# Twelve fully dense tables, bf16 turns in the prologue, and counts that lead each group of sums, in an embedding-bag kernel

## The chip, the cores and the metric

The kernel runs on one core of one Trainium2 chip. The metric is the device time of one execution in microseconds; before the change its median is 611.51 us over 3 runs (611.51 to 611.92).

## What is computed

16 tables of 12500 rows of 64 f32 values; 512 samples, each with a bag of 20 indices per table. Each bag is averaged, the 16 averages of a sample are joined to 1024 values, and a small network follows.

```python
pooled = jax.vmap(lambda w, i: w[i].mean(axis=1), in_axes=(0, 1), out_axes=1)(emb, idx)  # emb [16, 12500, 64], idx [512, 16, 20]
cat = pooled.reshape(512, -1)          # [512, 1024]
h = jax.nn.relu(cat @ W0 + b0)         # [512, 512]
h = jax.nn.relu(h @ W1 + b1)           # [512, 256]
out = h @ W2 + b2                      # [512, 1]
```

## The kernel before

Bags are averaged in two ways. For tables 12 to 15, and for the second half of the samples of table 11, GpSimd **gathers** the rows: one indirect DMA (L300) brings 128 rows, twenty of them fill a slot for 128 bags of a table, and VectorE sums a slot with one reduce (L456). There are four slots; slot g is reused once sum g is done. That is 18 slots (NG) and 360 gathers. `slot_sums_in(u)` (L92) says behind which half u VectorE takes which sum.

The other 11.5 tables are **dense**: a table is read whole, and the average is a matmul of counts with the table. A table has two halves of samples (hb 0 and 1), so there are NH = 23 halves, u = 2t + hb. In each half, for the 43 groups of three bags on each side, TensorE makes **counts** from one-hot comparisons (`count`, L652): a row index v is split as v = q x CH + h with CH = 98, onehot_q (L402) and onehot_h (L400) are made by VectorE with is_equal, onehot_h is weighed by ScalarE (L535, three bags share one int32 as three bytes), and 86 matmuls of 60 partitions on two row groups make the counts in PSUM: nine steps, three to a burst, on three pairs of banks (BANKS = 3). ScalarE (L553) and VectorE (L411) evict them to counts[hb] as int32, whose bytes are fp8 values. Then 98 matmuls **hi/mid** (L697) and 98 **lo** (L707) sum the table (split in three bf16 parts: hi, mid, lo) over its 98 row blocks into ps_sum[hb]; they come in seven pieces k of 14. ScalarE copies hi and mid (L542, L545), VectorE subtracts rest and lo (L381, L386); this is `split(t, k)`. A piece of the table comes by one DMA of SyncE (L249), three pieces in flight.

The order is written out by hand, and each engine works its queue in order. TensorE, in half u, sums half u and makes the counts of half u + 1 in three bursts between the groups (L715 to L729): hi/mid(0), burst 0, lo(0), hi/mid(1, 2, 3), burst 1, lo(1, 2, 3), hi/mid(4), burst 2, lo(4), hi/mid(5, 6), lo(5, 6). VectorE and ScalarE evict burst by burst with splits between: in a half with hb = 0 the splits 4, 5 and 6 of its table, with hb = 1 splits 0 to 3 of the next. After burst 2 come VectorE's one-hots for half u + 2 and ScalarE's weighing, then the splits 2 and 3 (hb = 1), the sums of slots and keep_sum (L421). `split` may write piece k only when lo(k) of the table before is done (piece_used).

**Prologue.** idx_in holds all indices with samples on the partitions. For the counts they must lie with (bag of three, index) on the partitions. 24 steps on VectorE (L341) and ScalarE (L518) spread them into an f32 tensor multiplied by a 0/1 residue, and f32 matmuls with a choosing matrix (`turn_indices`, L635) turn them: part 0 (tables 0, 1: 16 matmuls) and parts 1 and 2 (40 each). `find_qh` (L353) then makes q and h. index_h of all three parts releases half 0 (L684). The spread tensor lies in counts[1].

**End.** After the last half: turn_bags(0), the first layer's part for the dense tables (40 matmuls, L766), turn_bags(1), the split bags of table 11 (L756), the rest of the first layer, the second (L794) and the third (L800). W0 is loaded (L269 to L272) over counts that are no longer needed.

Of the kernel before, what the change touches and what calls it, by code (L numbers as in the profile page):

```python
# [20 lines left out]
ALU = mybir.AluOpType  # L21
ACT = mybir.ActivationFunctionType
AX = mybir.AxisListType
F32 = mybir.dt.float32
# [5 lines left out]
P = 128  # L30
# [3 lines left out]
def embedding_bags_mlp(nc, r_idx, emb, W0, b0, W1, b1, W2, b2, out):  # L34
# [8 lines left out]
    NH = 2 * TD - 1  # L43
    C = (T - TD) // 2
    BH0 = B // 2
# [13 lines left out]
    BH = F * X  # L59
    BS = 5  # L60
    STEPS = -(-Y // BS)
# [8 lines left out]
    assert J < 32 and F * J <= 60 and BS * CH <= 512 and BH <= 512 and BH >= BH0 and 5 * 2 * YP <= 512  # L70
    assert (TD - 1) * V + CH * P <= T * V and V * T < 2 ** 24 
    assert STEPS == 3 * BANKS and NP == 7
    R6_DVE = 4
# [6 lines left out]
    MUL6, SHIFT6 = 10923, 16  # L80
    assert all(b // R6 == b * MUL6 >> SHIFT6 for b in range(BH0)) and R6 == 6
# [10 lines left out]
    def slot_sums_in(u):  # L92
        return [g for g in range(NG) if min(-(-(29 * g + 16) // 22), NH) == u]

    with ExitStack() as ctx:
# [6 lines left out]
        def sem(name):  # L102
# [22 lines left out]
        dense_sum = sb("dense_sum", [P, TD // 2 * 2 * BH], F32)  # L125
# [5 lines left out]
        identity = sb("identity", [P, P], F32)  # L131

        idx_in = sb("idx_in", [P, BT, T * J], I32)
# [3 lines left out]
        bag_no = sb("bag_no", [P, 3, BT], I32)  # L137
        bag_f = sb("bag_f", [P, 2, BT], F32)
        residue = sb("residue", [P, BT, R6], F32)
        y_no = sb("y_no", [P, YP], F32)  # L140
        n_no = sb("n_no", [P, P], F32)
        choose_y = sb("choose_y", [P, BT, YP], F32)
# [9 lines left out]
        NS = BT * TD * P  # L152
        spread = counts[1][:].rearrange("p h x -> p (h x)").bitcast(F32)[:, 0:NS].rearrange(
            "p (n t c) -> p n t c", n=BT, t=TD)
# [4 lines left out]
        assert NS <= X * CH and 2 * NI <= TU * 2 * BH  # L159
# [36 lines left out]
        choice_made = sem("choice_made")  # L196
# [39 lines left out]
        def _(sp):  # L236

            for tables, arrived in ((slice(TD * J, T * J), gather_idx_landed), (slice(0, TD * J), idx_landed)):
                sp.dma_start(idx_in[:, :, tables],
                             r_idx.rearrange("(n p) t j -> p n (t j)", p=P)[:, :, tables]).then_inc(arrived, 16)  # L240
# [37 lines left out]
        def _(pool):  # L278
            nc.gpsimd.iota(bag_no[:, 0, :].rearrange("p (h n) -> p h n", h=2), [[0, 2], [P, BT // 2]], base=0,
                           channel_multiplier=1).then_inc(numbers_made, 1)  # L280
            nc.gpsimd.iota(part_no[:, 0:1], [[0, 1]], base=0, channel_multiplier=1).then_inc(numbers_made, 1)
            nc.gpsimd.iota(y_no[:], [[1, YP]], base=0, channel_multiplier=0,
                           allow_small_or_imprecise_dtypes=True).then_inc(numbers_made, 1)
            nc.gpsimd.iota(n_no[:], [[1, P]], base=0, channel_multiplier=0,
                           allow_small_or_imprecise_dtypes=True).then_inc(numbers_made, 1)
            for g in range(2):
                nc.gpsimd.memset(spread[:, :, :, 64 * g + F * J:64 * g + 64], 0.0).then_inc(pads_zeroed, 1)
            nc.gpsimd.memset(identity[:], 0.0).then_inc(zeroed, 1)
            pool.wait_ge(zeroed, 1)
# [16 lines left out]
        def _(dve):  # L306

            dve.wait_ge(numbers_made, 4)
            nc.vector.tensor_scalar(bag_no[:, 1, :], bag_no[:, 0, :], float(MUL6), None, ALU.mult).then_inc(dve_step, 1)
            dve.wait_ge(dve_step, 1)  # L310
            nc.vector.tensor_scalar(bag_no[:, 2, :], bag_no[:, 1, :], SHIFT6, None,
                                    ALU.logical_shift_right).then_inc(dve_step, 1)
            dve.wait_ge(dve_step, 2)
            nc.vector.tensor_copy(bag_f[:, 0, :], bag_no[:, 2, :]).then_inc(dve_step, 1)
            nc.vector.scalar_tensor_tensor(out=bag_f[:, 1, :], in0=bag_no[:, 2, :], scalar=float(-R6),
                                           in1=bag_no[:, 0, :], op0=ALU.mult, op1=ALU.add).then_inc(dve_step, 1)
            dve.wait_ge(dve_step, 4)
            for r in range(R6):
                nc.vector.tensor_scalar(residue[:, :, r], bag_f[:, 1, :], float(r), None,
# [504 lines left out]
```

## Time and profile before

| what | value |
|---|---|
| median of 3 runs | 611.51 us |
| the profiled execution | 614.21 us |
| span of its trace (first to last instruction) | 612.4 us |
| TensorE busy | 551.7 us (90%) |
| VectorE / ScalarE / GpSimd busy | 446.1 / 406.6 / 472.7 us |

The profile is one execution. PE is TensorE's matmuls, PEld its weight loads (which overlap them), DVE VectorE, ACT ScalarE, POOL GpSimd. A long busy time is not yet a bound: it has to be seen what each engine waited for, and at which place of the span.

### The profile page before, as it was taken

To read this page: it belongs to the slowest core of one execution; us is meant where nothing else is said; L and a number is where in the kernel's file an instruction comes from. 1 tells how busy PE (TensorE), PEld (TensorE's weight loads), DVE (VectorE), ACT (ScalarE), POOL (GpSimd) and SP (SyncE) were. 2 spreads that over 40 slices of the span, in tenths; PEclk is the share of its full clock that TensorE was granted. 3 is DMA by queue.
4 is the path that set the end of the run, shared out by engine and by line. 5 is a ranking of instruction groups with operands and counts; after the bars stand their busy time and mean duration, and the time that the engine had idled before them with its cause. 6 is when DMAs were issued, how large, how long until landed. Compare 5 with 4: busy or idle time off the path is not lost.

```text
span 612.4 us, 16380 instructions
## 1 busy us (share of the span) xinstructions
PE 551.7 (90%) x6686; PEld 425.3 (69%) x6686; DVE 446.1 (73%) x444; ACT 406.6 (66%) x511; POOL 472.7 (77%) x372
## 2 busy tenths in 40 slices
PE   3859999999999999999999995999795999969658
PEld 3747777777787877787778874778674778745223
DVE  5885689699799798897997956997782898451020
ACT  3765788788789697887886873886682797520002
POOL 6887888888788888887887887888887888777710
PEclk9999999999999999999999996999988899979969
DMA  6231424343323334242332332333331243651100
GB/s 184 51 107 28 138 56 123 92 108 108 86 77 107 81 81 137 77 127 71 101 109 81 79 107 58 105 107 84 79 105 28 78 110 115 158 116 26 27 8 1
DMA packets 27371, 53.94 MB, mean 88 GB/s; under 512 B 8787, under 2 KB 9811, under 8 KB 27348
## 3 DMA queue, kind: packets, MB, share of 16 engines
q1 hardware_dynamic: 15828, 41.82, 21.9%
q0 software_dynamic: 11520, 11.82, 10.1%
q8 instruction: 13, 0.21, 0.1%
q14 instruction: 10, 0.08, 0.1%
HBM read 53.61 MB, written 0.00 MB: 88 GB/s over the span
## 4 chain that ended last, share of the span: by engine, by line
POOL 46%; PE 19%; DVE 16%; issue 14%; ACT 3%; DMA 1%; POOLq 0%; SPq 0%; DVEq 0%; ACTq 0%
POOL rows L300 46%; PE ps_sum L697 9%; PE ps_sum L707 4%; DVE rest L381 3%; DVE onehot_h L400 3%; DVE counts L411 3%; DVE onehot_q L402 2%; PE ps_count L665 2%; PE ps_count L766 2%; ACT onehot_h L535 2%; DVE lo L386 1%; PE ps_sum L794 1%; DVE counts L341 1%; DVE bag_rows L456 1%; DMA idx_in<-in_r_idx 1%
## 5 line engine op out<-in xcount | busy, mean ns | idle before, releaser
L300 POOL DMA_INDIRECT rows<-in_L_rec_emb,idx_rows x360 | 471.1, 1309 | 111.2 <-issue 109.1
L697 PE MATMUL ps_sum<-counts,hi_mid 128*128 128x258 fp8e3 x2254 | 286.6, 282 | 13.0 <-DVE index_h L369 7.4
L697 PEld LDWEIGHTS ps_sum<-counts,hi_mid 128*128 128x128 bf16 x2254 | 212.5, 98 | 80.0 <-issue 33.4
L553 ACT ACTIVATE counts<-ps_count 128x490 int32<-128x490 f32 (+1 forms) x276 | 158.2, 686 | 51.1 <-PE ps_count L665 44.9
L707 PE MATMUL ps_sum<-counts,lo 128*64 128x258 fp8e3 x2254 | 157.1, 289 | 0.0
L707 PEld LDWEIGHTS ps_sum<-counts,lo 128*64 128x64 bf16 x2254 | 123.3, 112 | 18.8 <-issue 6.1
L411 DVE CAST counts<-ps_count 128x490 int32<-128x490 f32 x138 | 83.1, 646 | 55.8 <-PE ps_count L665 50.3
L545 ACT ACTIVATE hi_mid<-rest 128x896 bf16<-128x896 bf16 x84 | 80.3, 956 | 54.3 <-DVE rest L381 54.1
L535 ACT ACTIVATE onehot_h<-onehot_h,worth 128x4312 bf16<-128x4312 bf16 x23 | 89.5, 3889 | 29.7 <-DVE onehot_h L400 29.7
L386 DVE TENSOR_TENSOR lo<-rest 128x896 bf16<-128x896 f32 x84 | 91.7, 1092 | 2.9
L381 DVE TENSOR_TENSOR rest<-values 128x896 f32<-128x896 f32 x84 | 91.1, 1084 | 0.7
L665 PE MATMUL ps_count<-onehot_h,onehot_q 60*128 60x98 bf16 x1978 | 62.3, 212 | 22.7 <-DVE counts L411 18.5
L542 ACT ACTIVATE hi_mid<-values 128x896 bf16<-128x896 bf16 x84 | 80.6, 960 | 0.0
L665 PEld LDWEIGHTS ps_count<-onehot_h,onehot_q 60*128 60x128 bf16 x1978 | 50.6, 98 | 39.9 <-DVE counts L411 18.5
L402 DVE TENSOR_TENSOR onehot_q<-number,index_q 128x5632 bf16<-128x5632 bf16 x23 | 70.9, 3083 | 0.0
L456 DVE TENSOR_REDUCE bag_rows<-rows 128x64 f32<-128x1280 f32 x16 | 38.2, 2386 | 39.8 <-DMA rows<-in_L_rec_emb,idx_rows 39.8
L400 DVE TENSOR_TENSOR onehot_h<-number,index_h 128x4312 bf16<-128x4312 bf16 x23 | 54.8, 2383 | 0.1
L626 ACT ACTIVATE hi_mid<-ps_count,bias 128x512 f32<-128x512 f32 x4 | 2.8, 688 | 42.7 <-PE ps_count L766 42.7
L456 DVE TENSOR_REDUCE split_rows<-rows 128x64 f32<-128x1280 f32 x2 | 4.6, 2318 | 33.2 <-DMA rows<-in_L_rec_emb,idx_rows 33.2
L766 PE MATMUL ps_count<-dense_sum,counts 128*128 128x512 f32 x48 | 21.4, 592 | 0.0
L642 PE MATMUL ps_count<-choose_y,counts 128*128 128x44 f32 x80 | 17.5, 421 | 0.0
L642 PEld LDWEIGHTS ps_count<-choose_y,counts 128*128 128x128 f32 x80 | 17.3, 332 | 0.1
(50 smaller groups left out, 92.3 us busy)
## 6 DMA issues: line engine op xcount, KB each, us to landing
values<-in_L_rec_emb SPq DMA_DIRECT2D x84, 448.0 KB, 4.2
rows<-in_L_rec_emb,idx_rows POOLq DMA_INDIRECT x360
counts<-in_L_rec_W SPq DMA_DIRECT2D x2, 768.0 KB, 10.0
w<-in_L_rec_W SPq DMA_DIRECT2D x1, 512.0 KB
counts<-in_L_rec_W SPq DMA_DIRECT2D x1, 512.0 KB, 13.4
idx_in<-in_r_idx SPq DMA_DIRECT2D x1, 480.0 KB, 3.8
idx_in<-in_r_idx SPq DMA_DIRECT2D x1, 160.0 KB, 2.5
bias<-in_L_rec_b SPq DMA_DIRECT2D x1, 2.0 KB
```

Of the source, the lines that this page charges most:

```text
L300: nc.gpsimd.indirect_dma_start(rows[:, g % SLOTS, j, :], None, emb_rows, bass.IndirectOffsetOnAxis(ap=idx_rows[:, t - TG0, n, j:j + 1].bit ...
L381: nc.vector.tensor_tensor(rest[:, k % 2, :], values[:, k % 3, :], values_hi[k % 3], ALU.subtract).then_inc(rest_made, 1)
L386: nc.vector.tensor_tensor(lo[:, k, :], rest[:, k % 2, :], rest_hi[k % 2], ALU.subtract).then_inc(lo_made, 1)
L402: nc.vector.tensor_tensor(onehot_q[:], all_numbers(P), of(index_q, P), ALU.is_equal).then_inc(onehot_q_made, 1)
L411: nc.vector.tensor_copy(counts[hb][:, :, 2 * s * BS + 1:2 * (s * BS + n):2], count_bank(t, hb, s)[1][:, 0:n * CH].rearrange("p (y h) -> p ...
L535: nc.scalar.activation(onehot_h[:], onehot_h[:], ACT.Copy, scale=worth[:, 0:1]).then_inc(onehot_h_weighed, 1)
L542: nc.scalar.activation(hi_mid[:, k, :, 0, :], values_hi[k % 3].rearrange("p (c d) -> p c d", d=D), ACT.Copy).then_inc(hi_made, 1)
L545: nc.scalar.activation(hi_mid[:, k, :, 1, :], rest_hi[k % 2].rearrange("p (c d) -> p c d", d=D), ACT.Copy).then_inc(mid_made, 1)
L553: last = nc.scalar.activation(counts[hb][:, :, 2 * s * BS + g:2 * (s * BS + n) - 1 + g:2], count_bank(t, hb, s)[g][:, 0:n * CH].rearrange( ...
L665: last = nc.tensor.matmul(count_bank(t, hb, s)[g][:, yy * CH:(yy + 1) * CH], onehot_q[64 * g:64 * g + F * J, (s * BS + yy) // 2, :, (s * B ...
L697: nc.tensor.matmul(ps_sum[hb][:, 0:BH], hi_mid[:, k, c, :, :].rearrange("p a d -> p (a d)"), count_bytes[hb][:, k * PC + c, 0:F, :], start ...
L707: last = nc.tensor.matmul(ps_sum[hb][odd * D:(odd + 1) * D, 0:BH], lo[:, k, c * D:(c + 1) * D], count_bytes[hb][:, k * PC + c, 0:F, :], st ...
```

## The change

- NH goes from 23 to 24: the second half of table 11 is dense as well, and its two gathered slots (XB) and the code for them go. 320 gathers in 16 slots remain. The sums of slots stand behind other halves.
- Within a half there are three groups: a burst of counts, then the hi/mid sums of its pieces, then their lo sums; pieces (0, 1), (2, 3), (4, 5, 6).
- VectorE compares onehot_h for half u + 2 before its evictions of burst 2 and onehot_q after them.
- The dense indices are loaded by themselves, with six samples on each partition, 64 partitions for each half; the halves overlap. They are spread as two bf16 tensors (the low seven bits, and the rest), with two subtractions on VectorE and two copies on ScalarE per part, and turned with two bf16 matmuls per table against one constant matrix. Parts 1 and 2 are spread and turned behind the first counts.
- The first one-hots are made and weighed in two pieces (six of 22 pairs, and the rest).
- A half has 258 columns and there are 512 samples, so the second half starts at sample 254; its keep_sum waits for the one before.
- The W0 load waits for the first half of table 11.

```diff
-    NH = 2 * TD - 1
+    NH = 2 * TD
...
-        return [g for g in range(NG) if min(-(-(29 * g + 16) // 22), NH) == u]
+        return [g for g in range(NG) if min(-(-(66 * g + 22) // 41), NH) == u]
...
+            bags = r_idx.rearrange("b t j -> b (t j)")
+            sp.dma_start(idx_in[:], bags[:, TG0 * J:T * J].rearrange("(n p) c -> p n c", p=P)).then_inc(gather_idx_landed, 16)
+            for h in range(2):
+                sp.dma_start(idx_y[64 * h:64 * h + 64, :, :],
+                             bags[h * (B - SHARED):h * (B - SHARED) + SHARED, 0:TD * J].rearrange("(y r) c -> y r c", r=R6)
+                             ).then_inc(idx_landed, 16)
...
-            for n in range(BT):
-                for r in range(R6_DVE):
-                    c = 64 * (r // F) + J * (r % F)
-                    nc.vector.tensor_scalar(spread[:, n, :, c:c + J],
-                                            idx_in[:, n, 0:TD * J].rearrange("p (t j) -> p t j", t=TD),
-                                            residue[:, n, r:r + 1], None, ALU.mult).then_inc(spread_made, 1)
+            def spread_indices(i):
+                t0, t1, _ = INDEX_PARTS[i]
+                c = slice(t0 * J, t1 * J)
+                nc.vector.tensor_scalar(idx_low[:, :, c], idx_y[:, :, c], 2 ** LOW - 1, None,
+                                        ALU.bitwise_and).then_inc(low_made, 1)
+                dve.wait_ge(low_made, i + 1)
+                for g in range(2):
+                    nc.vector.tensor_tensor(
+                        spread[:, 0, t0:t1, 64 * g:64 * g + F * J].rearrange("p t (f j) -> p f t j", f=F),
+                        idx_y[:, F * g:F * g + F, c].rearrange("p f (t j) -> p f t j", j=J),
+                        idx_low[:, F * g:F * g + F, c].rearrange("p f (t j) -> p f t j", j=J),
+                        ALU.subtract).then_inc(spread_made, 1)
...
+            def first_one_hots():
+                compare(onehot_h, index_h, CH, 0, 0, 0, FIRST).then_inc(first_onehot_h_made, 1)
+                compare(onehot_q, index_q, P, 0, 0, 0, FIRST).then_inc(first_onehot_q_made, 1)
+                compare(onehot_h, index_h, CH, 0, 0, FIRST, YP // 2).then_inc(onehot_h_made, 1)
+                compare(onehot_q, index_q, P, 0, 0, FIRST, YP // 2).then_inc(onehot_q_made, 1)
...
-            one_hots(0, 0)
+            first_one_hots()
             for t in range(TD + 2, T):
                 gather_indices(t)
...
+            for i in (1, 2):
+                spread_indices(i)
             split(0, 0)
             for s in range(STEPS):
                 keep(0, 0, s)
-            one_hots(0, 1)
+            one_hot_h(0, 1)
+            one_hot_q(0, 1)
...
+                if comparing:
+                    one_hot_h((u + 2) // 2, (u + 2) % 2)
                 keep_burst(2)
                 if comparing:
-                    one_hots((u + 2) // 2, (u + 2) % 2)
+                    one_hot_q((u + 2) // 2, (u + 2) % 2)
...
                 for t in range(t0, t1):
                     at = (t - t0) * 2 * YP
-                    for n in range(BT):
-                        hb, i = n // (BT // 2), n % (BT // 2)
-                        last = nc.tensor.matmul(bank[:, at + hb * YP:at + (hb + 1) * YP], spread[:, n, t, :],
-                                                choose_y[:, n, :], start=(i == 0), stop=(i == BT // 2 - 1))
+                    for k in range(2):
+                        last = nc.tensor.matmul(bank[:, at:at + 2 * YP].rearrange("p (h y) -> p h y", h=2), spread[:, k, t, :],
+                                                chosen, start=(k == 0), stop=(k == 1))
...
-                sum_hi_mid(0)
-                count_burst(0)
-                sum_lo(0)
-                for k in (1, 2, 3):
-                    sum_hi_mid(k)
-                count_burst(1)
-                for k in (1, 2, 3):
-                    sum_lo(k)
-                sum_hi_mid(4)
-                count_burst(2)
-                sum_lo(4)
-                for k in (5, 6):
-                    sum_hi_mid(k)
-                for k in (5, 6):
-                    sum_lo(k)
+                for b, pieces in enumerate(((0, 1), (2, 3), (4, 5, 6))):
+                    count_burst(b)
+                    for k in pieces:
+                        sum_hi_mid(k)
+                    for k in pieces:
+                        sum_lo(k)
...
+            turn_indices(1)
             turn_indices(2)
```

## Rows read from the trace of the kernel before

**Rows 1.** The page: shares of the chain by engine; the costliest group.

```profile
POOL 46%; PE 19%; DVE 16%; issue 14%; ACT 3%; DMA 1%; POOLq 0%; SPq 0%; DVEq 0%; ACTq 0%
...
L300 POOL DMA_INDIRECT rows<-in_L_rec_emb,idx_rows x360 | 471.1, 1309 | 111.2 <-issue 109.1
```

**Rows 2.** Timeline: start us, length us, what, [idle before, releaser]; the last gather and sum.

```profile
583.76 0.94 POOL L300 DMA_INDIRECT rows<-in_L_rec_emb,idx_rows  x1 [0.30 <-issue]
...
586.14 2.29 DVE L456 TENSOR_REDUCE split_rows<-rows 128x64 f32<-128x1280 f32 x1 [22.05 <-DMA rows<-in_L_rec_emb,idx_rows]
```

**Rows 3.** The page's groups: the count matmuls, with what their idle waited for.

```profile
L665 PE MATMUL ps_count<-onehot_h,onehot_q 60*128 60x98 bf16 x1978 | 62.3, 212 | 22.7 <-DVE counts L411 18.5
```

**Rows 4.** Timeline of TensorE at the end.

```profile
557.21 17.33 PE L766 MATMUL ps_count<-dense_sum,counts 128*128 128x512 f32 x40
...
589.18 5.39 PE L766 MATMUL ps_count<-gathered_sum,counts 128*128 128x512 f32 x8
```

**Rows 5.** Timeline of TensorE from half 2 into half 3.

```profile
88.37 1.82 PE L697 MATMUL ps_sum<-counts,hi_mid 128*128 128x258 fp8e3 x14
...
91.86 5.15 PE L697 MATMUL ps_sum<-counts,hi_mid 128*128 128x258 fp8e3 x42
96.94 0.86 PE L665 MATMUL ps_count<-onehot_h,onehot_q 60*128 60x98 bf16 x30
97.73 2.66 PE L707 MATMUL ps_sum<-counts,lo 128*64 128x258 fp8e3 x42
100.33 1.84 PE L697 MATMUL ps_sum<-counts,hi_mid 128*128 128x258 fp8e3 x14
102.10 0.78 PE L665 MATMUL ps_count<-onehot_h,onehot_q 60*128 60x98 bf16 x26
102.81 1.02 PE L707 MATMUL ps_sum<-counts,lo 128*64 128x258 fp8e3 x14
103.76 3.50 PE L697 MATMUL ps_sum<-counts,hi_mid 128*128 128x258 fp8e3 x28
107.18 1.84 PE L707 MATMUL ps_sum<-counts,lo 128*64 128x258 fp8e3 x28
108.95 1.84 PE L697 MATMUL ps_sum<-counts,hi_mid 128*128 128x258 fp8e3 x14
111.40 0.87 PE L665 MATMUL ps_count<-onehot_h,onehot_q 60*128 60x98 bf16 x30 [0.61 <-ACT onehot_h L535]
```

**Rows 6.** Timeline of GpSimd: a gather beside onehot_q's comparison.

```profile
128.35 2.70 POOL L300 DMA_INDIRECT rows<-in_L_rec_emb,idx_rows  x1 [0.30 <-issue]
```

**Rows 7.** Timeline of the prologue, up to half 0.

```profile
5.09 4.80 DVE L341 TENSOR_SCALAR counts<-idx_in,residue 128x240 f32<-128x240 int32 x16 [1.24 <-DMA idx_in<-in_r_idx]
...
10.04 3.61 PE L642 MATMUL ps_sum<-choose_y,counts 128*128 128x44 f32 x16 [10.04 <-DVE counts L341]
...
14.79 2.40 DVE L400 TENSOR_TENSOR onehot_h<-number,index_h 128x4312 bf16<-128x4312 bf16 x1
...
22.76 7.02 ACT L553 ACTIVATE counts<-ps_count 128x490 int32<-128x490 f32 x12
...
29.32 2.38 DVE L400 TENSOR_TENSOR onehot_h<-number,index_h 128x4312 bf16<-128x4312 bf16 x1
...
44.92 3.17 PE L697 MATMUL ps_sum<-counts,hi_mid 128*128 128x258 fp8e3 x14 [7.36 <-DVE index_h L369]
```

**Rows 8.** The page's groups: evictions, weighing, a subtraction of split, onehot_q.

```profile
L411 DVE CAST counts<-ps_count 128x490 int32<-128x490 f32 x138 | 83.1, 646 | 55.8 <-PE ps_count L665 50.3
...
L535 ACT ACTIVATE onehot_h<-onehot_h,worth 128x4312 bf16<-128x4312 bf16 x23 | 89.5, 3889 | 29.7 <-DVE onehot_h L400 29.7
...
L381 DVE TENSOR_TENSOR rest<-values 128x896 f32<-128x896 f32 x84 | 91.1, 1084 | 0.7
...
L402 DVE TENSOR_TENSOR onehot_q<-number,index_q 128x5632 bf16<-128x5632 bf16 x23 | 70.9, 3083 | 0.0
```

**Rows 9.** Timeline of TensorE: counts after a long idle.

```profile
443.27 1.41 PE L665 MATMUL ps_count<-onehot_h,onehot_q 60*128 60x98 bf16 x30 [3.29 <-DVE counts L411]
```

More of the change, by code:

```diff
@@ L79, in embedding_bags_mlp @@
     R6 = 2 * F
-    MUL6, SHIFT6 = 10923, 16
-    assert all(b // R6 == b * MUL6 >> SHIFT6 for b in range(BH0)) and R6 == 6
+    LOW = 7
+    YC = (0, (HALF_AT[1] - (B - SHARED)) // R6 + 64)
+    assert B - SHARED >= 0 and (HALF_AT[1] - (B - SHARED)) % R6 == 0 and YC[1] + Y == P and V <= 2 ** (LOW + 8)
     emb_rows = emb.rearrange("t v d -> (t v) d")
@@ L306, in _ @@
         def _(dve):
[L308 to L319, printed above, removed]
-                                        ALU.is_equal).then_inc(choice_made, 1)
-            for n in range(BT):
-                nc.vector.tensor_scalar(choose_y[:, n, :], y_no[:], bag_f[:, 0, n:n + 1], None,
-                                        ALU.is_equal).then_inc(choice_made, 1)
             def gather_indices(t):
                 nc.vector.tensor_scalar(idx_rows[:, t - TG0, :, :],
-                                        idx_in[:, :, t * J:(t + 1) * J], float(t * V), None,
+                                        idx_in[:, :, (t - TG0) * J:(t - TG0 + 1) * J], float(t * V), None,
                                         ALU.add).then_inc(gather_idx_made, 1)
@@ L417, in keep_sum @@
                 dve.wait_ge(part_kept, 2 * t + hb + 1)
-                at = (2 * (t - TU * upper) + hb) * BH
+                if hb == 1:
+                    dve.wait_ge(half_kept, 2 * t + hb + 2)
+                at = (t - TU * upper) * B + HALF_AT[hb]
                 where = slice(D * upper, D * upper + D)
-                dst = dense_sum[where, bass.ds(at, BH)] if not isinstance(t, int) else dense_sum[where, at:at + BH]
+                dst = dense_sum[where, at:at + BH]
                 nc.vector.scalar_tensor_tensor(out=dst.rearrange("p (x f) -> p f x", f=F),
@@ L512, in _, with spread_low @@
             numbers(0, P // 2)
-            act.wait_ge(idx_landed, 16)
-            act.wait_ge(choice_made, R6 + BT)
-            for n in range(BT):
-                for r in range(R6_DVE, R6):
-                    c = 64 * (r // F) + J * (r % F)
-                    nc.scalar.activation(spread[:, n, :, c:c + J],
-                                         idx_in[:, n, 0:TD * J].rearrange("p (t j) -> p t j", t=TD), ACT.Copy,
-                                         scale=residue[:, n, r:r + 1]).then_inc(spread_made, 1)
+            def spread_low(i):
+                t0, t1, _ = INDEX_PARTS[i]
+                act.wait_ge(low_made, i + 1)
+                for g in range(2):
+                    nc.scalar.activation(
+                        spread[:, 1, t0:t1, 64 * g:64 * g + F * J].rearrange("p t (f j) -> p f t j", f=F),
+                        idx_low[:, F * g:F * g + F, t0 * J:t1 * J].rearrange("p f (t j) -> p f t j", j=J),
+                        ACT.Copy).then_inc(spread_made, 1)
+            spread_low(0)
             numbers(P // 2, P)
@@ L569, in _ @@
             act.wait_ge(worth_made, 1)
-            weigh(0, 0)
+            act.wait_ge(first_onehot_h_made, 1)
+            nc.scalar.activation(onehot_h[:, 0:FIRST, :, :], onehot_h[:, 0:FIRST, :, :], ACT.Copy,
+                                 scale=worth[:, 0:1]).then_inc(first_onehot_h_weighed, 1)
+            act.wait_ge(onehot_h_made, 1)
+            nc.scalar.activation(onehot_h[:, FIRST:, :, :], onehot_h[:, FIRST:, :, :], ACT.Copy,
+                                 scale=worth[:, 0:1]).then_inc(onehot_h_weighed, 1)
+            for i in (1, 2):
+                spread_low(i)
             split(0, 0)
```

117 lines of the change are left out of this document (60 added, 57 removed).

## The prediction

> **What bounds the kernel now.** I read the chain that ended last first, then the group of the gathers and the last of them, then who TensorE waits for, then TensorE's part of the timeline. The chain lies for 46% on GpSimd and for only 19% on TensorE. The 360 gathers take 1309 ns each and 109.1 us of issue gaps: 471.1 + 109.1 = 580.2 us [rows 1], from some 4 us until the last one starts at 583.76 [rows 2]. TensorE is held back by them twice. Its count matmuls waited 18.5 us for VectorE's evictions [rows 3], which stood behind sums of gathered rows that had not landed. At the end, 40 first-layer matmuls start at 557.21 and take 17.3, some 1.0 of turning follows, and the next layer work starts only at 589.18 [rows 4]. Two resources are close together: the gathers (first), and TensorE, whose half of a table takes 20.6 us (88.37 to 108.95) without an idle inside [rows 5].
>
> **Gathers: 360 to 320.** Table 11 becomes fully dense (XB from 2 to 0). An unhindered gather takes 0.94 us and 0.30 of issue, 1.24 together [rows 2]. What the mean has above this, 471.1 - 360 x 0.94 = 132.7 us [rows 1], comes from VectorE: a gather beside a one-hot comparison takes 2.70 [rows 6]. So it goes with VectorE's work and not with the number of gathers. New GpSimd time: 320 x 1.24 = 397, + 132.7, + 3.5 for one more pair of comparisons (two gathers longer by 1.76), + about 2 for new subtractions in the prologue (below): 535. From about 4 that ends at 539; landing takes 2.4 (583.76 to the row sum at 586.14) and the sum 2.3 [rows 2], so the last gathered bags are ready at 543.7.
>
> On these subtractions the Trainium skill (SBUF — State Buffer, the paragraphs on the engine ports) says that a VectorE instruction with two SBUF inputs can keep GpSimd out for its whole length. The 2.70 us gather [rows 6] agrees; by the rule the six subtractions cost the gathers too, by none of it the sum would end 2 us earlier, and neither is near the path below.
>
> **Start.** Now: idx_in is used from 5.09, the spreading ends before 10.04, sixteen f32 turns take 3.61, the first comparison starts at 14.79, ScalarE's evictions of the first counts at 22.76, the comparison for half 1 at 29.32, and half 0 at 44.92, released by index_h [rows 7]. After: the dense indices arrive as 2 x 368 KB (two DMAs to 64 partitions each, 256 bags read twice) instead of 480 KB. No row has this transfer; its extra lies between 0 and under 4 us (a second transfer like the first). I take 1.5, since only 257 KB are added: 6.6. Then one AND of 240 elements (0.3) and two subtractions of 120 (0.25 each), between the 240-element step of 0.38 and the 896-element one of 1.08 [rows 7, 8]; ScalarE's two copies lie beside them: 7.6. Four bf16 matmuls 0.5, and find_qh 1.1 as now (10.04 + 3.61 to 14.79): comparisons start at 9.25, 5.5 earlier. VectorE then does 5.5 of comparisons in four pieces, 0.25 of gather indices, twice 1.4 of spreading (parts 1 and 2, formerly ahead of the first turn) and split(0,0) 2.1: until 19.9. ScalarE's weighing in two pieces, two spread_low and split also end at 19.85, so the evictions start 2.9 earlier than 22.76. Counting six of 22 pairs early gives nothing more: the third step waits for the first eviction. From the comparison for half 1 on VectorE's order is as before, and the later turns (20 bf16 matmuls in place of 80 f32) lie beside it. Half 0 starts at 44.92 - 2.9 = 42.0; bounds 40.5 and 44.5.
>
> **One more half.** Half 23 counts nothing beside it. The W0 load, formerly behind half 21, waits for half 22's end and has the 18.1 us of half 23 to land in: nothing, but beyond that each us is on the path.
>
> **The order inside a half** [rows 5]. From start to start, 14 hi/mid take 1.77, 28 3.42, 42 5.08: 1.66 per 14 and 0.11 once per group. 14 lo take 0.95, 28 1.77, 42 2.60: again 0.83 and 0.11. 30 counts take 0.79, 26 0.71. A half has eleven groups now and nine after: counts 0.79, hi/mid(28) 3.42, lo(28) 1.77; these again; counts 0.71, hi/mid(42) 5.08, lo(42) 2.60. Sum 20.35, with the loop's branch 20.4: 0.2 less than 20.6. Two switches, counts to hi/mid and lo to counts, are in no row. I bound each by 0 and 0.25 (none or two of the usual 0.11) and take 0.11, which all four measured kinds cost.
>
> The leading hi/mid group gave the one-hots 1.77 of cover, and this goes: TensorE now stands at the half's head until they are weighed, with the whole half queued behind. At 111.40 they are late by 0.61 beyond the cover [rows 5], so 2.4 after the half's start. But one_hot_h moves ahead of VectorE's last two evictions. I walk it with a split at 2.1, three pairs of evictions at 1.25, 1.25 and 1.0, one_hot_h 2.3, one_hot_q 3.0, weighing 3.8, a row sum 2.4 [rows 2, 8]. The third burst is counted at 12.7 and seen at 12.9; one_hot_h ends 15.2, the delayed evictions 16.2, one_hot_q 19.3, the weighing 19.1. The half ends at 20.4, so 1.1 are left, and the evictions hold up nobody. In odd halves (hb 1) splits 2 and 3 follow and VectorE comes free at 3.7 of the next half; its first evictions are done by 5.0, and the second burst wants their banks at 6.0 (now at 8.6, 88.37 to 96.94). With a row sum there it comes free at 5.9: the burst stalls 0.6, and the next one-hots end 0.1 late. That is 0.75 for each sum in an odd half, by the new formula u = 1, 3, 7, 9, 11, 17, 19: 5.3 us. Sums in even halves vanish in the odd half's wait for piece_used (lo(0) is done at 5.15). The rows are there: a slot of 20 gathers takes 32 us (20 x 1.61 [rows 1]), the sums now stand 1.61 halves (33 us) apart instead of 1.32 (27 us), some 30 us behind the landings. So the 18.5 [rows 3] go. The new wait of odd halves for half_kept is for VectorE's own previous step: nothing.
>
> **Sum.** Start 42.0; half 0 20.4 + 2.2 at the low clock (fourteen hi/mid 3.17 busy instead of 1.84 [rows 7, 5], counts 1.41 instead of 0.87 [rows 9, 5], 0.3 for the matmuls after them); 22 halves x 20.4 = 448.8; stalls 5.3; half 23 18.1 (20.35 less 2.29 of counts). The halves end at 536.8. Tail: turn 1.0, first layer 17.3, turn 1.0 [rows 4] to 556, 12 us behind the gathers' 543.7, which so leave the end. From 589.18 to the end 23.2 pass now, of which eight matmuls after the idle took 5.39 instead of 8 x 0.43 [rows 4]: 21.3 stay. Span 577.4, against 612.4. The run with this profile took 614.21 and the median is 611.51, the span less 0.9: **576.5 us**.
>
> **Rivals.**
> A. VectorE holds up every half by some 0.6 (the idle at 111.40 [rows 5]). For it: the cover is gone, and evictions 3.5, three splits 6.4, comparisons 5.3, a row sum 2.4 and keep_sum 0.4 make 18.0 of 20.4 us, with four splits 20.1. Against: the 1.1 above. 22 x 0.6 = 13: 590.
> B. The early one_hot_h does not help, and each half pays the whole 2.4 of 111.40. 22 x 2.4 = 53: 629, slower than before; it decides from 35/22 = 1.6 us per half. Against: that lateness came from splits 5 and 6 and a row sum, 6.6 us, ahead of the evictions.
> C. The 138 switches (six in 23 halves) to and from counts cost nothing, 15 less, and the stalls too, 5.3 less. But after 543.7 a turn and 21.3 follow, so it stops near 567.
> D. The clock falls at the seven stalls: after an idle of 3.29 thirty counts took 1.41 [rows 9]. 7 x 2.2 = 15: 592. Against: after 0.61 they took 0.87, as elsewhere [rows 5].
> The skill (TensorE: Matmul & The Clock Gate, "A second HAM failure mode") tells of a clock that goes back and forth with short idles between groups; the row after 0.61 does not show it.
> E. The gathers stay at the end, if the comparisons, now apart, each hit more of them: one more gather longer by half of 1.76 in 24 halves is 21 us, over the 12 in hand: 543.7 + 21 + 1 + 23.2, so 588.
>
> **How the numbers follow.** Forecast 0.62 (571 to 583: start, stalls, half of the switches' bounds), A 0.15, B 0.03, C 0.11, D 0.04, E 0.04, about as before 0.01. The range runs from C to A: 567 to 590. Some 0.2% is what can be told from no change. Faster 0.96, same 0.01, slower 0.03 (B).
>
> **What would show it.** Right: half 0 starts at 41 to 43; halves are 20.3 to 20.5 apart, some 21.1; TensorE has no idle over 1 us after half 0; the last gather starts before 540 and the second turn does not wait. Wrong: an idle ahead of the leading counts in every half (A, B); group starts other than 0.11 beyond the matmuls after counts or lo (C); 1.41 counts in mid-course (D); a last row sum after 556 (E).

## The result and the profile after

The changed kernel takes **603.41 us** (median of 4 runs, 602.64 to 603.91) against 611.71: ratio 0.985 (95% interval 0.981 to 0.989). So the gain is 1.5%, where 5.7% were forecast, and 603.4 lies above the range of 567 to 590. The profiled run has a span of 602.1 us.

First the page of the changed kernel: the chain by engine, and the groups of the gathers and the count matmuls, which answer to [rows 1] and [rows 3].

```profile
POOL 58%; issue 15%; PE 14%; DVE 9%; DMA 2%; ACT 1%; POOLq 0%; SPq 0%; DVEq 0%
...
L306 POOL DMA_INDIRECT rows<-in_L_rec_emb,idx_rows x320 | 472.5, 1477 | 98.7 <-issue 96.9
...
L691 PE MATMUL ps_count<-onehot_h,onehot_q 60*128 60x98 bf16 x2064 | 64.7, 210 | 39.6 <-DVE counts L415 20.9
```

There are forty gathers fewer, and yet they take 472.5 us where 360 took 471.1: the mean rose from 1309 to 1477 ns. The chain lies on GpSimd even more than before (58% after 46%). TensorE still waits 20.9 us for VectorE's evictions (18.5 before).

TensorE itself does what was worked out. Its timeline over half 1, the start of half 2, and the second burst there (answers to [rows 5]):

```profile
65.68 0.87 PE L691 MATMUL ps_count<-onehot_h,onehot_q 60*128 60x98 bf16 x30
66.49 3.50 PE L723 MATMUL ps_sum<-counts,hi_mid 128*128 128x258 fp8e3 x28
69.91 1.83 PE L733 MATMUL ps_sum<-counts,lo 128*64 128x258 fp8e3 x28
71.68 0.86 PE L691 MATMUL ps_count<-onehot_h,onehot_q 60*128 60x98 bf16 x30
...
77.66 0.77 PE L691 MATMUL ps_count<-onehot_h,onehot_q 60*128 60x98 bf16 x26
78.37 5.15 PE L723 MATMUL ps_sum<-counts,hi_mid 128*128 128x258 fp8e3 x42
83.45 2.67 PE L733 MATMUL ps_sum<-counts,lo 128*64 128x258 fp8e3 x42
86.14 0.88 PE L691 MATMUL ps_count<-onehot_h,onehot_q 60*128 60x98 bf16 x30
...
92.64 1.00 PE L691 MATMUL ps_count<-onehot_h,onehot_q 60*128 60x98 bf16 x30 [0.42 <-DVE counts L415]
```

A half takes 20.46 us (65.68 to 86.14), without an idle ahead of its leading counts. Thirty counts take 0.81 or 0.79 to the next group, 28 lo 1.77 to the counts: both switches that no row had shown cost the 0.11 of the others. The half with a row sum behind it stalls by 0.42 in its second burst. TensorE loses its time at two other places: in half 21, and in front of the second turn at the end. With the sum of gathered rows that each of them waited for:

```profile
490.33 2.29 DVE L466 TENSOR_REDUCE bag_rows<-rows 128x64 f32<-128x1280 f32 x1 [11.06 <-DMA rows<-in_L_rec_emb,idx_rows]
494.00 1.41 PE L691 MATMUL ps_count<-onehot_h,onehot_q 60*128 60x98 bf16 x30 [8.50 <-DVE counts L415]
495.34 4.51 PE L723 MATMUL ps_sum<-counts,hi_mid 128*128 128x258 fp8e3 x28
...
548.39 1.16 PE L771 MATMUL ps_count<-identity,bag_rows 128*128 128x128 f32 x8
...
572.65 0.94 POOL L306 DMA_INDIRECT rows<-in_L_rec_emb,idx_rows  x1 [0.30 <-issue]
575.15 2.29 DVE L466 TENSOR_REDUCE bag_rows<-rows 128x64 f32<-128x1280 f32 x1 [22.78 <-DMA rows<-in_L_rec_emb,idx_rows]
577.50 0.80 PE L771 MATMUL ps_count<-identity,bag_rows 128*128 128x128 f32 x2 [10.11 <-DVE bag_rows L466]
578.18 6.04 PE L785 MATMUL ps_count<-gathered_sum,counts 128*128 128x512 f32 x8
```

Both are waits for gathered rows: VectorE's sum of slot 12 (slots are numbered from 0) waited 11.06 us for its rows, and the last gather starts at 572.65, where 538 was worked out.
Why the gathers are slow is seen next to the comparisons. Timeline of GpSimd and VectorE in half 3 of the changed kernel (to be held against [rows 6], where the comparisons follow each other):

```profile
119.44 0.94 POOL L306 DMA_INDIRECT rows<-in_L_rec_emb,idx_rows  x1 [0.30 <-issue]
120.08 2.40 DVE L389 TENSOR_TENSOR onehot_h<-number,index_h 128x4312 bf16<-128x4312 bf16 x1 [3.01 <-PE ps_count L691]
120.69 2.61 POOL L306 DMA_INDIRECT rows<-in_L_rec_emb,idx_rows  x1 [0.30 <-issue]
123.36 3.08 DVE L389 TENSOR_TENSOR onehot_q<-number,index_q 128x5632 bf16<-128x5632 bf16 x1
123.61 3.65 POOL L306 DMA_INDIRECT rows<-in_L_rec_emb,idx_rows  x1 [0.30 <-issue]
127.56 1.82 POOL L306 DMA_INDIRECT rows<-in_L_rec_emb,idx_rows  x1 [0.30 <-issue]
```

A gather that starts while a comparison runs is held until the comparison ends (120.08 + 2.40 = 122.48) and then needs 0.82 more (to 123.30). It gets these 0.82 during the evictions, with which it would not have collided: the gathers of this kernel that start during an eviction or a row sum all take 0.94 or 0.95. After 0.30 of issue the next gather starts at 123.61, 0.25 behind the start of onehot_q, and loses all of it: 3.65 us.

### The profile page after: what moved, and what is told of

It is laid out like the page before. It is cut to its first block, busy times and chain, and to the rows that moved or that the text cites. A ratio compares the mean times of both kernels' runs of the same rounds, so it can differ in the third digit from the quotient of the medians.

```text
span 602.1 us, 16762 instructions
## 1 busy us (share of the span) xinstructions
PE 540.2 (90%) x6892; PEld 421.2 (70%) x6892; DVE 447.2 (74%) x430; ACT 418.0 (69%) x524; POOL 474.2 (79%) x331
## 4 chain that ended last, share of the span: by engine, by line
POOL 58%; issue 15%; PE 14%; DVE 9%; DMA 2%; ACT 1%; POOLq 0%; SPq 0%; DVEq 0%
POOL rows L306 58%; PE ps_sum L723 6%; PE ps_sum L733 3%; DVE onehot_q L389 2%; PE ps_count L785 2%; DVE rest L378 2%; PE ps_count L691 2%; DVE onehot_h L389 1%; DMA idx_y<-in_r_idx 1%; PE ps_sum L813 1%; DVE counts L415 1%; DVE bag_rows L466 1%; ACT hi_mid L560 1%; ACT counts L568 1%; DMA rows<-in_L_rec_emb,idx_rows 0%
## 5 line engine op out<-in xcount | busy, mean ns | idle before, releaser
L306 POOL DMA_INDIRECT rows<-in_L_rec_emb,idx_rows x320 | 472.5, 1477 | 98.7 <-issue 96.9
L723 PE MATMUL ps_sum<-counts,hi_mid 128*128 128x258 fp8e3 x2352 | 293.3, 281 | 0.0
L723 PEld LDWEIGHTS ps_sum<-counts,hi_mid 128*128 128x128 bf16 x2352 | 222.9, 97 | 55.6 <-issue 0.6
L568 ACT ACTIVATE counts<-ps_count 128x490 int32<-128x490 f32 (+1 forms) x288 | 164.9, 688 | 21.9 <-PE ps_count L691 21.0
L733 PE MATMUL ps_sum<-counts,lo 128*64 128x258 fp8e3 x2352 | 152.3, 280 | 0.0
L691 PE MATMUL ps_count<-onehot_h,onehot_q 60*128 60x98 bf16 x2064 | 64.7, 210 | 39.6 <-DVE counts L415 20.9
L415 DVE CAST counts<-ps_count 128x490 int32<-128x490 f32 x144 | 86.3, 642 | 7.7 <-PE ps_count L691 7.2
L389 DVE TENSOR_TENSOR onehot_h<-number,index_h 128x4312 bf16<-128x4312 bf16 (+2 forms) x25 | 57.8, 2313 | 33.7 <-PE ps_count L691 33.5
L389 DVE TENSOR_TENSOR onehot_q<-number,index_q 128x5632 bf16<-128x5632 bf16 (+2 forms) x25 | 74.0, 2959 | 0.0
L428 DVE SCALAR_TENSOR_TENSOR dense_sum<-ps_sum,part_sum 64x258 f32<-64x258 f32 x24 | 12.0, 499 | 26.2 <-ACT part_sum L581 25.8
L581 ACT ACTIVATE part_sum<-ps_sum 64x258 f32<-64x258 f32 x24 | 9.2, 382 | 30.5 <-PE ps_sum L733 30.3
L785 PEld LDWEIGHTS ps_count<-dense_sum,counts 128*128 128x128 f32 x48 | 9.0, 190 | 11.0 <-issue 11.0
```

What stands on the lines that cost most here:

```text
L306: nc.gpsimd.indirect_dma_start(rows[:, g % SLOTS, j, :], None, emb_rows, bass.IndirectOffsetOnAxis(ap=idx_rows[:, t - TG0, n, j:j + 1].bit ...
L389: return nc.vector.tensor_tensor(onehot[:, y0:y1, :, :], number[:, 0:n, :].rearrange("p (a n) e -> p a n e", a=1).to_broadcast([P, y1 - y0 ...
L415: nc.vector.tensor_copy(counts[hb][:, :, 2 * s * BS + 1:2 * (s * BS + n):2], count_bank(t, hb, s)[1][:, 0:n * CH].rearrange("p (y h) -> p ...
L568: last = nc.scalar.activation(counts[hb][:, :, 2 * s * BS + g:2 * (s * BS + n) - 1 + g:2], count_bank(t, hb, s)[g][:, 0:n * CH].rearrange( ...
L691: last = nc.tensor.matmul(count_bank(t, hb, s)[g][:, yy * CH:(yy + 1) * CH], onehot_q[64 * g:64 * g + F * J, (s * BS + yy) // 2, :, (s * B ...
L723: nc.tensor.matmul(ps_sum[hb][:, 0:BH], hi_mid[:, k, c, :, :].rearrange("p a d -> p (a d)"), count_bytes[hb][:, k * PC + c, 0:F, :], start ...
```

## The experiments

Theory: VectorE's two evictions between onehot_h and onehot_q make the gathers slow. Rivals: the new order on TensorE does (it tears split 0 apart: VectorE's second subtraction of it waits for lo(0)), or the twelfth dense table brings little by itself, or TensorE and VectorE have lost time besides. The last four runs ask another question: what is left to gain once the gathers are no longer the bound. All kernels were measured beside the kernel before (611.7 to 613.2 us).

| kernel | time us | ratio to before | mean gather ns | last gather starts |
|---|---|---|---|---|
| before | 611.71 | 1 | 1309 (x360) | 583.76 |
| the change | 603.41 | 0.985 | 1477 | 572.65 |
| onehot_q directly behind onehot_h | 583.45 | 0.951 | 1383 | 542.77 |
| one eviction between | 583.33 | 0.952 | 1407 | 550.13 |
| both evictions ahead of the comparisons | 584.77 | 0.956 | 1420 | 554.63 |
| before, comparisons set apart | 636.59 | 1.038 | 1372 (x360) | 606.46 |
| old order on both engines | 584.11 | 0.953 | 1357 | 534.60 |
| old order on TensorE, onehot_q behind onehot_h | 600.33 | 0.979 | 1376 | 540.29 |
| sum ahead of onehot_h | 574.31 | 0.937 | 1375 | 540.13 |
| the same, indices of two tables by themselves | 571.29 | 0.932 | 1372 | 539.31 |
| onehot_q behind onehot_h, indices of two tables by themselves | 579.88 | 0.946 | 1385 | 543.28 |

**The comparisons together again.**

```diff
                 if comparing:
                     one_hot_h((u + 2) // 2, (u + 2) % 2)
-                keep_burst(2)
                 if comparing:
                     one_hot_q((u + 2) // 2, (u + 2) % 2)
+                keep_burst(2)
```

> The changed kernel with onehot_q directly behind onehot_h, both ahead of the evictions of burst 2. Theory (the evictions between the two comparisons let each of two gathers lose a whole comparison: 2.61 + 3.65 us where the kernel before had 2.25 + 2.70): the long gathers of over 3 us vanish, the mean gather falls from 1477 to about 1390 ns, the last one starts some 25 us earlier (near 548), and the time is near 582. Rival (the gathers are slower because the splits are torn apart by the wait for lo, or because of the order on TensorE): the mean stays at 1450 or more and the time at 598 to 604.

583.45 us (ratio 0.951, 0.949 to 0.954): 20 us less than the change, by one exchange in VectorE's order. Its gathers, and its timeline at the same place:

```profile
L306 POOL DMA_INDIRECT rows<-in_L_rec_emb,idx_rows x320 | 442.6, 1383 | 98.7 <-issue 97.2
```

```profile
120.22 2.40 DVE L389 TENSOR_TENSOR onehot_h<-number,index_h 128x4312 bf16<-128x4312 bf16 x1 [2.99 <-PE ps_count L691]
120.97 2.47 POOL L306 DMA_INDIRECT rows<-in_L_rec_emb,idx_rows  x1 [0.30 <-issue]
122.54 3.09 DVE L389 TENSOR_TENSOR onehot_q<-number,index_q 128x5632 bf16<-128x5632 bf16 x1
123.74 2.69 POOL L306 DMA_INDIRECT rows<-in_L_rec_emb,idx_rows  x1 [0.30 <-issue]
```

The 0.82 + 0.30 us of the held gather now lie inside onehot_q, so the next one meets only the rest of it. The last gather starts 29.9 us earlier, which is also what the group got shorter by (472.5 - 442.6). TensorE waits for no gathered rows any more: the chain lies for 75% on it. Its idles are those worked out, a little larger: in the seven halves after an odd half's sum 0.41 to 0.76 in the second burst and 0.27 to 0.50 at the next half's head (onehot_q ends late), 6.8 us where 5.3 were in the sum. Some long gathers are left: at 142.53 one takes 3.13, where onehot_h starts 0.08 before it.

**How much the gap matters.** The changed kernel, with one eviction between and one behind.

```diff
-                keep_burst(2)
+                if counting:
+                    keep((u + 1) // 2, (u + 1) % 2, 6)
                 if comparing:
                     one_hot_q((u + 2) // 2, (u + 2) % 2)
+                if counting:
+                    keep((u + 1) // 2, (u + 1) % 2, 8)
```

> The changed kernel with one eviction (0.6 us) in place of two between onehot_h and onehot_q; the other goes behind onehot_q. Theory (a gather held up by onehot_h needs 0.82 us after its end and 0.30 of issue to the next gather, and whatever part of these 1.12 us does not lie inside onehot_q is lost): the mean gather lies between 1383 ns (no eviction between) and 1477 (two), near 1440, and the time between 583 and 603, near 593. Rival (it is the one of gathers hit, all or nothing): either of the two ends.

The gathers did as expected in kind: the same pair of gathers takes 2.46 + 3.27, between 2.47 + 2.69 without a gap and 2.61 + 3.65 with both evictions.

```profile
123.11 3.08 DVE L389 TENSOR_TENSOR onehot_q<-number,index_q 128x5632 bf16<-128x5632 bf16 x1
123.73 3.27 POOL L306 DMA_INDIRECT rows<-in_L_rec_emb,idx_rows  x1 [0.30 <-issue]
```

The mean is 1407 ns, nearer to no gap than the 1440 expected. The expected time missed: 583.33, as without a gap, not 593. In this version and the next TensorE never waits for the last gathered rows, with the last gather at 550.13 and 554.63; there TensorE is the bound, and more speed in the gathers buys nothing.

**The old place of the evictions, with TensorE's new order.**

```diff
+                keep_burst(2)
                 if comparing:
                     one_hot_h((u + 2) // 2, (u + 2) % 2)
-                keep_burst(2)
```

> The changed kernel with VectorE's old order at this place: evictions of burst 2, onehot_h, onehot_q. The gathers as in the run with onehot_q directly behind onehot_h, so under the theory again near 582; but the weighed one-hots come 1.0 us later, at 20.1 of a half of 20.4, and after a half with a row sum 1.1 late: up to 8 us more idle of TensorE ahead of the leading counts. Rival: 598 to 604.

584.77 us. TensorE waits 0.75 to 0.86 us at the head of the seven halves after an even half that follows a sum, for the weighing. The time came as expected, but the gathers' mean is 1420 and not 1383. In onehot_q the gathers lost no more than with onehot_q behind onehot_h (42.0 and 41.9 us in all); the rest was lost in onehot_h and in the subtractions of `split` (table in the section on why the prediction was wrong). So adjacency removes what the gap had added at onehot_q, and the other losses move with where VectorE's work falls against the gathers' beat. What sets those was not tested.

**The same move in the kernel before.** Nothing else is changed there: onehot_h, evictions of burst 2, onehot_q.

```diff
+                if comparing:
+                    one_hots((u + 2) // 2, (u + 2) % 2, 0)
                 keep_burst(2)
                 if comparing:
-                    one_hots((u + 2) // 2, (u + 2) % 2)
+                    one_hots((u + 2) // 2, (u + 2) % 2, 1)
```

> The kernel before with only this: onehot_h ahead of the evictions of burst 2 and onehot_q behind them. Theory: the gathers lose 1.3 to 1.8 us more in each of 21 halves, the mean rises from 1309 to about 1400 ns, and the kernel, which ends with the gathers, takes 635 to 645. Rival (the order of the comparisons is without effect on the gathers): 611 as before.

636.59 us (ratio 1.038, 1.034 to 1.042), 24 us slower, and the pattern is the same in a kernel with none of the other edits:

```profile
L300 POOL DMA_INDIRECT rows<-in_L_rec_emb,idx_rows x360 | 493.8, 1372 | 111.2 <-issue 109.4
```

```profile
81.69 2.90 POOL L300 DMA_INDIRECT rows<-in_L_rec_emb,idx_rows  x1 [0.30 <-issue]
84.66 3.07 DVE L404 TENSOR_TENSOR onehot_q<-number,index_q 128x5632 bf16<-128x5632 bf16 x1
84.90 3.66 POOL L300 DMA_INDIRECT rows<-in_L_rec_emb,idx_rows  x1 [0.30 <-issue]
```

The gathers got 22.7 us longer (493.8 - 471.1), and the last one starts 22.7 later. That is 1.0 us for each half, where 1.3 to 1.8 were expected, and a mean of 1372 instead of 1400 ns. The place of one comparison in VectorE's order is worth 4% here.

**TensorE with fewer gathers.** In this kernel each slot from the fifth on issues ten gathers instead of twenty; the sums read all twenty places, of which half then hold older rows, so the averages of the gathered tables are not the right ones.

```diff
-                for j in range(J):
+                for j in range(J if g < SLOTS else J // 2):
...
-                dve.wait_ge(rows_landed[g % SLOTS], 16 * J * (g // SLOTS + 1))
+                dve.wait_ge(rows_landed[g % SLOTS], 16 * J + 8 * J * (g // SLOTS))
```

> The changed kernel with 10 of 20 gathers from the fifth slot on (80 + 120 gathers; the other rows of a slot keep what an earlier slot left there, and the sums still read all twenty). If the gathers alone are the difference between 577 and 603, TensorE's part of the prediction shows here: no stall over 1 us after half 0, and a span of 577 to 580. If TensorE or VectorE has lost time besides, it stays above 585.

The span is 578.8 us (one execution). Half 0 starts at 43.15; less the 1.15 that this is late, 577.65 stands against the 577.4 of the sum. TensorE after half 0 has no idle above 0.75 us. So what was worked out for TensorE held, and beside the later start it was the gathers that made up the miss.

**The twelfth table and the prologue without the new order.**

```diff
-                for b, pieces in enumerate(((0, 1), (2, 3), (4, 5, 6))):
+                sum_hi_mid(0)
+                count_burst(0)
+                sum_lo(0)
...
+                keep_burst(2)
                 if comparing:
                     one_hot_h((u + 2) // 2, (u + 2) % 2)
-                keep_burst(2)
```

> The changed kernel with the kernel before's order inside a half on both engines: TensorE's eleven groups, and VectorE's evictions of burst 2 ahead of both comparisons. What is left of the change is the twelfth dense table, the sums of slots behind other halves, and the prologue. Theory (the new order, not the dense table, made the gathers slow): mean gather near 1350 to 1390 ns, no stall for rows, halves of 20.7, and 582 to 588: about 18 us faster than the whole change. Rival (the twelfth table itself brings little): 598 or more.

584.11 us (ratio 0.953, 0.950 to 0.955). The gathers are as the sum had them:

```profile
L306 POOL DMA_INDIRECT rows<-in_L_rec_emb,idx_rows x320 | 434.4, 1357 | 98.7 <-issue 97.2
```

434.4 - 320 x 0.94 = 133.6 us above the unhindered time, against 132.7 before and 138 in the sum. So the dense table and the prologue bring 28 us together (they were not run apart), and the new order, as it was made, gave 19 of them back.

**TensorE's old order with onehot_q behind onehot_h.**

```diff
-                for b, pieces in enumerate(((0, 1), (2, 3), (4, 5, 6))):
+                sum_hi_mid(0)
+                count_burst(0)
...
```

> The version with onehot_q directly behind onehot_h, with TensorE's order of groups as in the kernel before (eleven groups a half, hi/mid(0) ahead of the first burst). By 0.11 us for a switch between groups the half takes 20.6 instead of 20.4, 4.8 us more in all, but the stalls of 6.6 us at the early second burst and at the half's head go, as both have their old cover back: 580 to 583, so the leading counts are worth nothing by themselves. The splits 0 are no longer torn apart by the wait for lo(0), so the mean gather falls from 1383 to 1340 to 1360 ns. Rival (the leading counts are what brings the gain over 612): 587 or more.

A miss: 600.33 us, not 580 to 583. TensorE idles at the head of every half:

```profile
107.24 1.82 PE L723 MATMUL ps_sum<-counts,hi_mid 128*128 128x258 fp8e3 x14 [1.27 <-DVE counts L415]
128.82 1.82 PE L723 MATMUL ps_sum<-counts,hi_mid 128*128 128x258 fp8e3 x14 [0.89 <-DVE counts L415]
```

The half waits for the evictions of its own counts. With the third burst 13.8 instead of 12.0 us into the half, and these evictions behind both comparisons, they end after the half does. I had looked only at the one-hots, not at the second wait at a half's head. So the leading counts are worth something after all: they make room for the comparisons ahead of the evictions. The two orders belong together. Against the old order on both engines (584.11) they bring no more than 0.7 us, 583.45. The mean gather fell to 1376 ns only, not to 1340 to 1360: untorn, the subtractions held the gathers 5.6 us less in all, and onehot_h held them 3.2 us more.

**The row sum where VectorE waits.** On the version with onehot_q behind onehot_h, in odd halves.

```diff
                 elif counting:
                     split(t + 1, 1)
+                    for g in slot_sums_in(u):
+                        sum_slot(g)
                 if comparing:
                     one_hot_h((u + 2) // 2, (u + 2) % 2)
...
-                for g in slot_sums_in(u):
-                    sum_slot(g)
+                if hb == 0 or not counting:
+                    for g in slot_sums_in(u):
+                        sum_slot(g)
```

> The version with onehot_q directly behind onehot_h (583.45 us), and in odd halves the sum of a slot taken ahead of onehot_h, where VectorE waits 3.0 us for the third burst, instead of behind the splits 2 and 3. Theory: TensorE's two idles after such a sum (0.41 to 0.76 in the second burst, 0.27 to 0.50 ahead of the next half) are VectorE's lateness from this sum, seven times about 0.95: 6.6 us less, 576 to 578. Rival (the idles come from the splits or the evictions, not from the sum): 583 as it was.

574.31 us (ratio 0.937, 0.935 to 0.939), 9 less. The chain of this kernel, and TensorE's first counts of half 0; from there to the end of the halves TensorE has no idle:

```profile
PE 92%; DVE 4%; ACT 1%; DMA 1%; issue 1%; SPq 0%; DVEq 0%
```

```profile
43.57 1.41 PE L694 MATMUL ps_count<-onehot_h,onehot_q 60*128 60x98 bf16 x30 [14.46 <-DVE index_h L366]
```

The stalls were the sum's. From half 0 to the first turn TensorE takes 489.8 us where it took 498.0. Of these 8.2 us 6.8 are the idles, and 0.8 that the seven bursts after a stall took 0.99 or 1.00 us each, the same thirty counts 0.87 elsewhere. Whether the move would bring as much with TensorE's old order was not tried.

**The late indices.** On the version with onehot_q behind onehot_h: two small transfers for tables 0 and 1, then two for the rest.

```diff
-                sp.dma_start(idx_y[64 * h:64 * h + 64, :, :],
+                sp.dma_start(idx_y[64 * h:64 * h + 64, :, 0:2 * J],
...
+            for h in range(2):
+                sp.dma_start(idx_y[64 * h:64 * h + 64, :, 2 * J:TD * J],
...
+            dve.wait_ge(late_idx_landed, 32)
             for i in (1, 2):
                 spread_indices(i)
```

> The version with onehot_q directly behind onehot_h, with the indices of tables 0 and 1 loaded by two small DMAs of their own ahead of the other ten tables'. In the changed kernel VectorE waits until 8.9 us for both transfers, where 6.6 was predicted. Theory: the 720 KB of the transfer are what is late; the small part lands near 5, all up to half 0 starts some 3 to 4 us earlier (near 40), and the time is 579 to 580. Rival (the landing is bound by the pieces, 768 of them either way, or the start by something else): the start of half 0 stays within 1 us of 43.

579.88 us, 3.6 less. The first step of VectorE on these indices, in the changed kernel and here:

```profile
8.92 0.28 DVE L328 TENSOR_SCALAR counts<-idx_y 128x240 int32<-128x240 int32 x1 [5.34 <-DMA idx_y<-in_r_idx]
```

```profile
4.42 0.28 DVE L333 TENSOR_SCALAR counts<-idx_y 128x240 int32<-128x240 int32 x1 [0.79 <-DMA idx_y<-in_r_idx]
```

Half 0 starts at 39.61 instead of 43.01. As many pieces (768) as before have to land ahead of this step, so it was the 720 KB of the transfer that were late; in the other runs with it this step starts between 7.7 and 8.4.

**Both together**, on the version with the early sum:

> The sum of a slot ahead of onehot_h in odd halves (574.31 us) and the indices of tables 0 and 1 in two DMAs of their own (3.6 us less on the version with onehot_q behind onehot_h). TensorE is without idle after half 0, so both add up: 570 to 571.5. Rival (the gathers become the bound again, whose last one starts at 540 and is followed by at least 27 us): 570 would be the least that can be had, with idle at the second turn if it is that.

**571.29 us** (ratio 0.932, 0.930 to 0.935), the fastest of all, 32 us under the change. TensorE runs from half 0 at 39.60 to the end without an idle, at full clock. The rival's floor is near: the last gather starts at 539.31, and the second turn begins at 546.87.

**A split that is not torn apart.**

```diff
+                if k == 0:
+                    dve.wait_ge(piece_used, NP * t + 1)
                 nc.vector.tensor_tensor(rest[:, k % 2, :], values[:, k % 3, :], values_hi[k % 3],
```

> The version with the sum ahead of onehot_h in odd halves (574.31 us), where VectorE waits for lo(0) of the table before ahead of both subtractions of split 0, not between them. Theory (a gather needs 0.82 us after the instruction that held it up, and this is lost where the next one of VectorE does not follow at once): the 11 torn pairs cost the gathers up to 1.1 us each, so the last gather starts 5 to 12 us earlier than 540; the time stays at 573 to 576, as TensorE bounds. Rival: the last gather starts within 3 us of 540.

The theory missed here: the last gather starts at 546.15, 6 us later instead of 5 to 12 earlier (mean 1394 ns), and the time (575.03, one execution) stays. The pair is together, and the gathers lost 5.3 us less in the subtractions of `split`; but VectorE's later work has moved against the gathers, they lost 11.0 us more in onehot_h, and twelve of them take 3 us or more, none before. The rule that was read at the comparisons gives what one gather loses, not a total that could be added up.

## Why the prediction was wrong

- **The failed step** is the term of the gathers: what the mean has above 0.94 us "goes with VectorE's work and not with the number of gathers", so that 132.7 us were carried over. With the order of VectorE as before it is right (133.6 against 132.7). But it was carried over to a kernel in which this work is in another order. It measured 171.7 (472.5 - 300.8) instead of 138. The run with the comparisons together puts 29.9 of it on the two evictions between them, and the kernel before with the same edit 22.7.

What the gathers lost can be sorted by the VectorE instruction that held each of them, the one after whose end it ran for 0.82 us. The loss of a gather is its time less 0.94; 1.1 to 1.5 us that belong to none of the three stand in the last column alone.

| kernel | in onehot_h, us | in onehot_q | in the subtractions of `split` | all |
|---|---|---|---|---|
| before | 37.8 | 40.4 | 53.4 | 132.7 |
| before, comparisons set apart | 39.3 | 60.5 | 54.1 | 155.4 |
| old order on both engines | 37.4 | 41.9 | 53.1 | 133.6 |
| the change | 42.4 | 62.5 | 65.6 | 171.7 |
| one eviction between | 39.8 | 54.5 | 53.7 | 149.3 |
| onehot_q directly behind onehot_h | 39.8 | 41.9 | 58.7 | 141.8 |
| both evictions ahead of the comparisons | 45.2 | 42.0 | 65.3 | 153.6 |

The loss in onehot_q follows the gap: 40 to 42 us in every kernel with the comparisons adjacent, 54.5 with one eviction between, 60.5 and 62.5 with two. Of the 38.1 us that the change lost more than the old order on both engines, 20.6 are this, 12.5 lie in the subtractions and 5.0 in onehot_h. What the last two depend on stays open: they are the same two that moved when split 0 was kept whole, the one down and the other up.

- **Rival E** was the mechanism that came, with a chance of 0.04 and a price of 21 us; the gathers took 34 us more than in the sum, and the 12 us in hand were gone. Not more gathers were held in the comparisons; the one held in onehot_q was held longer, and 21 us happened to be the right size for that part alone. It could have been read in the kernel before:

```profile
124.84 2.38 DVE L400 TENSOR_TENSOR onehot_h<-number,index_h 128x4312 bf16<-128x4312 bf16 x1
125.80 2.25 POOL L300 DMA_INDIRECT rows<-in_L_rec_emb,idx_rows  x1 [0.30 <-issue]
127.14 3.08 DVE L402 TENSOR_TENSOR onehot_q<-number,index_q 128x5632 bf16<-128x5632 bf16 x1
```

  The held gather runs 2.25, the next 2.70 [rows 6], and 0.82 + 0.30 us after the first comparison lie inside the second. Setting the comparisons apart takes up to these 1.1 us away in each of 22 halves, 24 us, twice what was in hand.
- **The row sums**: "some 30 us behind the landings" rested on the forecast pace, 32 us for a slot (33.4 by the prediction's own 535 us for 16 slots). Slots took 37.3 us (3.86 to 451.12 for twelve), so the rows of slot 12 came 11.06 us after VectorE was ready for them.
- **The start**: 43.95 instead of 42.0. The landing was guessed at 6.6, and VectorE could begin at 8.92 (the 257 KB of the guess mix two units; 720 less 480 is 240); from there to the first comparison 2.56 passed, as worked out (2.65). Of the earlier start only 1.0 reached half 0.
- **Right**: the half of 20.4; 0.11 for both unseen switches; the 1.1 us of room for the one-hots; nearly the 0.75 per sum in an odd half (halves of 21.11 to 21.39 in the changed kernel, 0.7 to 1.0 longer; with onehot_q behind onehot_h 1.2 for each); W0 in time; the end of 21.3 (560.04 to 581.5 is 21.5 with onehot_q behind onehot_h). Rivals A and B did not come: the changed kernel has no idle ahead of leading counts. C did not: the switches cost what the others do. D did not: after 0.42 to 0.80 counts took at most 1.00, after 8.50 1.41.

## What to carry to other kernels

If one engine's instructions are held up by another's, then their cost depends on the order and the gaps of the other's, not on its busy time alone: keep the blocking instructions together, and put what doesn't block ahead of them or behind them, not between. That takes away what the gap costs; the other losses can still move by some 10 us with an edit, so the total has to be measured. Where two resources are within a few per cent of each other, an edit on the one must be priced on the other, gather by gather. A sum or any short work with no hurry belongs where its engine waits anyway.

## What the runs showed of the hardware

- A gather that starts while a VectorE instruction with two SBUF inputs runs ends 0.82 us after that instruction, however long it has to wait: 1.82 to 3.66 us in the rows above. The longest gathers are therefore those that start just behind the start of such an instruction. Within 0.03 us of its start or end a few go the other way (57.26 in the kernel before, 0.02 behind such a start: 0.95). One that starts before it is not held: 119.44 took 0.94, with onehot_h from 120.08. Nor is one that starts during an eviction (one input, in PSUM) or a row sum: 0.94 to 0.95. This agrees with the Trainium skill (SBUF — State Buffer, "SBUF: two separate sides"), by which the one that starts first has the shared ports.
- By the same section the loser is blocked fully. For VectorE the runs do not show that: onehot_q starts at 122.54 while the held gather runs on to 123.44, and takes 3.09, as with no gather under way at its start (3.08 at 123.36).
- The transfer of two times 360 KB of indices let VectorE begin between 7.7 and 8.9 us of the span, and the parts of it for tables 0 and 1 (160-byte runs), loaded ahead by themselves, at 4.4.
